# Query projection split by contraction half, last context rows broadcast by DMA, and a reordered first stage of scores in an fp32 transformer block

**Profile.** How to read it: one execution, slowest core, us unless ns; L and a number is a source line. 1 busy time by engine, 2 the same in 40 slices (tenths; PEclk the granted TensorE clock), 3 DMA queues, 4 the chain that set the end, 5 groups by cost and what they waited for, 6 DMA issues and landing times.

```text
span 116.2 us, 2431 instructions; the slowest of 8 cores (114.5 to 116.2 us)
## 1 busy us (share of the span) xinstructions
PE 104.9 (90%) x938; PEld 92.8 (80%) x938; DVE 58.7 (50%) x163; ACT 62.4 (54%) x141; POOL 78.3 (67%) x76
## 2 busy tenths in 40 slices
PE   0998999968789999999999796999999999999990
PEld 0867998856667989888788683878989999999980
DVE  0601227867696877961114487457973444223431
ACT  4104009453364769897921299472738687664520
POOL 6500169999006979398999038999705999999800
PEclk9999999999999999999999999999999999999999
DMA  2999999999994000730199999930000850000001
GB/s 61 144 252 248 340 280 255 331 340 266 353 350 175 16 3 3 254 158 0 51 289 263 327 282 301 378 152 0 6 0 0 292 205 0 6 0 0 0 0 48
DMA packets 4853, 18.66 MB, mean 161 GB/s; under 512 B 997, under 2 KB 2282, under 8 KB 3178
## 3 DMA queue, kind: packets, MB, share of 16 engines
q1 hardware_dynamic: 4834, 18.51, 51.1%
q10 hardware_dynamic: 8, 0.00, 0.0%
HBM read 18.38 MB, written 0.13 MB: 159 GB/s over the span
## 4 chain that ended last, share of the span: by engine, by line
PE 70%; DVE 22%; issue 2%; ACT 2%; POOL 1%; POOLq 0%
PE ps L957 6%; PE ps L990 6%; PE ps L959 5%; PE ps L958 5%; PE ps L1238 4%; PE ps L1243 4%; PE ps L1237 4%; PE ps L1037 4%; PE ps L1077 4%; PE ps L965 3%; PE ps L978 3%; PE ps L1148 3%; DVE pr L786 3%; PE ps L1253 3%; PE ps L1091 3%; PE ps L1009 3%
## 5 line engine op out<-in xcount | busy, mean ns | idle before, releaser
L495 POOL TENSOR_TENSOR fw_l<-fw_raw,fw_h 128x768 fp32r<-128x768 f32 (+2 forms) x30 | 50.1, 1704 | 7.5 <-ACT fw_h L524 7.5
L524 ACT ACTIVATE fw_h<-fw_raw 128x768 fp32r<-128x768 f32 (+2 forms) x30 | 21.9, 791 | 0.0
L1237 PE MATMUL ps<-fw_h,x_h 128*128 128x384 f32 (+1 forms) x38 | 13.4, 354 | 0.2 <-ACT x_h L524 0.2
L931 DVE TENSOR_TENSOR hT_l<-ps,hT_h 128x384 fp32r<-128x384 f32 (+1 forms) x10 | 5.3, 530 | 16.3 <-ACT hT_h L524 16.2
L1238 PE MATMUL ps<-fw_l,x_h 128*128 128x384 f32 (+1 forms) x38 | 12.7, 335 | 0.0
L965 PE MATMUL ps<-ident 128*128 128x128 f32 x60 | 9.2, 301 | 2.9 <-POOL sel L438 2.9
L965 PEld LDWEIGHTS ps<-ident 128*128 128x128 f32 x60 | 8.5, 211 | 3.6 <-POOL sel L438 2.9
L566 ACT ACTIVATE ps<-ps,mx 128x257 f32<-128x257 f32 x16 | 7.1, 445 | 7.3 <-DVE mx L777 4.5
L667 ACT ACTIVATE sg<-ps,lnt 128x384 f32<-128x384 f32 (+1 forms) x10 | 5.4, 554 | 8.0 <-PE ps L1243 6.2
L1243 PE MATMUL ps<-fw_h,x_l 128*128 128x384 f32 (+1 forms) x38 | 9.7, 337 | 0.0
L461 POOL TENSOR_TENSOR cn_h<-cn,zero 128x512 fp32r<-128x512 f32 x4 | 4.2, 1038 | 7.5 <-PE ps L959 7.3
(11 more groups left out here) (154 smaller groups left out, 252.0 us busy)
## 6 DMA issues: line engine op xcount, KB each, us to landing
fw_raw<-in_ffn SPq DMA_DIRECT2D x9, 1152.0 KB, 12.7
ct<-in_ctxT SPq DMA_DIRECT2D x4, 258.0 KB, 10.5
wq<-in_wqT SPq DMA_DIRECT2D x1, 1024.0 KB, 8.1
wk<-in_wk SPq DMA_DIRECT2D x2, 512.0 KB, 10.0
cn<-in_ctx SPq DMA_DIRECT2D x4, 256.0 KB, 10.8
wv<-in_wvT SPq DMA_DIRECT2D x1, 1024.0 KB, 15.9
wo<-in_woT SPq DMA_DIRECT2D x1, 1024.0 KB, 19.7
lw<-in_lwT SPq DMA_DIRECT2D x1, 1024.0 KB, 22.2
```

The lines of the kernel that those rows point to most:

```text
L495: nc.gpsimd.tensor_tensor(fw_l[s][:, w], fw_raw[s][:, w], f32(fw_h[s][:, w]), ALU.subtract).then_inc(fw_low, 1)
L524: return nc.scalar.activation(dst, src, ACT.Identity)
L1237: mm(dst, x3_h[:, kc, :], weights(fw_h, kc), start=kc == 0, stop=False)
```

**Timings so far.**

| | before |
|---|---|
| time, median of 3 runs | 117.78 us (117.73 to 118.27) |
| profiled execution, its time | 117.9 us |
| profiled execution, span of the slowest core | 116.2 us |
| spans of the 8 cores | 114.5 to 116.2 us |
| TensorE busy, share of the span | 104.9 us, 90% |
| VectorE, ScalarE, GpSimd busy | 58.7, 62.4, 78.3 us |
| chain that ended last | PE 70%, DVE 22%, issue 2%, ACT 2%, POOL 1% |
| granted TensorE clock, mean | 1.00 (2.4 GHz) on the slowest core |

**Reference program.**

```python
# x: (32, 32, 256), ctx: (32, 257, 256); per core 4 batches = 128 rows of x
h = layernorm(x)
q = h @ Wq.T + bq                 # 16 heads of 64
k = ctx @ Wk.T + bk
v = ctx @ Wv.T + bv
att = softmax(q @ k.T / 8)        # per head, over 257 keys
x = x + (att @ v) @ Wo.T + bo
h = layernorm(x)
x = x + linear_attention(h)       # 16 heads of 16, softplus features, causal
h = layernorm(x)
x = x + moe(h) + shared_swiglu(h) # 8 experts, top 2, width 352
```

**Change tried.**

- `keep_warm` at the start issues 9 filler products instead of 4, and waits only for the identity.
- The last row of each context is no longer loaded once, spread over the partitions by TensorE and copied by ScalarE; one DMA for each context writes it to all 128 partitions, in the load queue behind that context.
- The query weights are loaded in two halves of the contraction. The projection runs over the first half for all eight blocks of 128 outputs, then over the second, into eight PSUM banks.
- The load order changes: half of the key weights, the transposed context 0, the other half; the query bias goes through ScalarE's queue.
- The four folds follow each other. The two steps of the scores' bias stand between the fp32 scores of context 0, and VectorE's maxima no longer hold up the low parts.
- GpSimd splits the transposed context 3 ahead of context 2.

```diff
-SCORES_IN = ((0, 0), (0, 1), (1, 0), (0, 2), (0, 3), (1, 1), (1, 2), (1, 3))
...
-WARM = {"start": 4, "norm": 8, "features": 7, "mask": 1, "halves": 1, "divide": 3, "copy": 2, "center": 4}
+WARM = {"start": 9, "norm": 8, "features": 7, "mask": 1, "halves": 1, "divide": 3, "copy": 2, "center": 4}
...
-        sel4 = sb("sel4", [NB, NB, P])
+        ones_row = sb("ones_row", [1, P])
...
-        last_rows = sb("last_rows", [NB, D])
...
-        LAST_BANK = (4, 5)
-        Q_BANK = (1, 2)
+        Q_BANK = (4, 0)
         FOLD_BANK = (((4, 5), (6, 7)), ((1, 2), (3, 0)))
-        QB_BANK = 0
+        QB_BANK = 7
...
-            return t + 1 if b == 0 else QT + 2 * (b - 1) + t // 2 + 1
+            return max(t, 1) if b == 0 else QT + 2 * (b - 1) + t // 2
...
             sp.dma_start(x[:], a["x"]).then_inc(ld["x"], 16)
-            sp.dma_start(wq[:], a["wqT"]).then_inc(ld["wq"], 16)
-            sp.dma_start(bq_sb[:], a["bq"]).then_inc(ld["bq"], 16)
-            for i in range(2):
+            for kc in range(KC):
+                sp.dma_start(wq[:, kc], a["wqT"][:, kc]).then_inc(wq_ld[kc], 16)
+
+            def load_wk(i):
                 w = slice(4 * i, 4 * i + 4)
                 sp.dma_start(wk[:, w], a["wk"][:, w]).then_inc(wk_ld[i], 16)
-            sp.dma_start(bk_sb[:], a["bk"]).then_inc(ld["bk"], 16)
...
             def load_ct(b):
...
+            def spread_last(b):
+                sp.dma_start(cn_last[:, b], a["ctx"][b, NK - 1].partition_broadcast(P)).then_inc(cn_ld[b], 16)
+
+            load_wk(0)
             load_ct(0)
+            load_wk(1)
+            sp.dma_start(bk_sb[:], a["bk"]).then_inc(ld["bk"], 16)
             load_ct(1)
             load_cn(0)
+            spread_last(0)
             load_ct(2)
             load_cn(1)
+            spread_last(1)
+            load_ct(3)
             load_cn(2)
-            load_ct(3)
+            spread_last(2)
             load_cn(3)
+            spread_last(3)
             sp.dma_start(fw_raw[0][:], a["ffn"][:, 0:FW]).then_inc(fw_ld[0], 16)
             sp.dma_start(wv[:], a["wvT"]).then_inc(ld["wv"], 16)
             sp.dma_start(bv_sb[:], a["bv"]).then_inc(ld["bv"], 16)
@@ -434,9 +434,7 @@
             st.link(nc.gpsimd.memset(ident[:], 0.0))
...
-            st.link(nc.gpsimd.memset(sel4[:], 0.0))
-            st.link(nc.gpsimd.affine_select(out=sel4[:], in_=sel4[:], compare_op=ALU.not_equal, fill=1.0,
-                                            base=0, pattern=[[-1, NB], [0, P]], channel_multiplier=1))
+            st.link(nc.gpsimd.memset(ones_row[:], 1.0))
...
             def split_cn(b):
-                pool.wait_ge(cn_ld[b], 16)
+                pool.wait_ge(cn_ld[b], 32)
...
             keep_last(0)
             split_ct(1)
-            pool.wait_ge(last_copied, 2)
             split_cn(0)
             split_ct(2)
             split_cn(1)
+            split_ct(3)
             split_cn(2)
-            split_ct(3)
             split_cn(3)
             pool.wait_ge(ld["gate"], 16)
             split(gate_h[:], gate_l[:], gate[:], gate_ready, 0)
...
-            act.dma_start(last_rows[:], a["ctx"][:, NK - 1, :]).then_inc(ld["last"], 16)
+            act.dma_start(bq_sb[:], a["bq"]).then_inc(ld["bq"], 16)
...
-            for i in range(2):
-                act.wait_ge(last_made, i + 1)
-                copy(cn_last[:, 2 * i:2 * i + 2, :], ps[:, LAST_BANK[i], :].rearrange("p (b d) -> p b d", d=D)
-                     ).then_inc(last_copied, 1)
...
             fold_copies(0, 0)
             fold_copies(0, 1)
             fold_copies(1, 0)
-            exp(0, 0)
-            exp(0, 1)
             fold_copies(1, 1)
-            exp(0, 2)
-            exp(0, 3)
+            exps(0)
...
             dve.wait_ge(ld["bq"], 16)
             for i in range(2):
                 dve.wait_ge(q_made, i + 1)
-                V.tensor_tensor(q[:, 4 * i:4 * i + 4, :], bank3(Q_BANK[i], 4),
+                V.tensor_tensor(q[:, 4 * i:4 * i + 4, :], ps[:, Q_BANK[i]:Q_BANK[i] + 4, 0:P],
                                 bq_sb[:, 4 * i:4 * i + 4, None].broadcast_to([P, 4, P]), ALU.add
                                 ).then_inc(q_ready, 1)
 
...
                 dve.wait_ge(qb_made, 2)
-                V.tensor_copy(qb[:], ps[:, QB_BANK, P:P + NB * QT].rearrange("p (b t) -> p b t", t=QT)
-                              ).then_inc(qb_ready, 1)
+                made = ps[:, QB_BANK, P:P + NB * QT].rearrange("p (b t) -> p b t", t=QT)
+                st.link(V.tensor_scalar(qbs[:], made, SCALE, None, ALU.mult))
+                V.scalar_tensor_tensor(qb_left[:], made, -SCALE, qbs[:], ALU.mult, ALU.add).then_inc(qb_ready, 1)
                 dve.wait_ge(qb_ready, 2)
-                st.link(V.tensor_scalar(qbs[:], qb[:], SCALE, None, ALU.mult))
-                st.link(V.scalar_tensor_tensor(qb_left[:], qb[:], -SCALE, qbs[:], ALU.mult, ALU.add))
...
-            def maximum(b, t):
-                top = ps[:, S_BANK + t, NKP + 2:NKP + 3]
-                dve.wait_ge(scores_made, made(b, t))
-                st.link(V.tensor_reduce(top, ps[:, S_BANK + t, 0:NK], AX.X, ALU.max))
-                V.scalar_tensor_tensor(mx[:, b, t:t + 1], top, -SCALE, qb_left[:, b, t:t + 1], ALU.mult, ALU.add
-                                       ).then_inc(bias_ready, 1)
+            def top_score(b, t):
+                dve.wait_ge(scores_made, QT * b + t + 1)
+                st.link(V.tensor_reduce(ps[:, S_BANK + t, NKP + 2:NKP + 3], ps[:, S_BANK + t, 0:NK], AX.X, ALU.max))
+
+            def exp_bias(b, t, n):
+                tt = slice(t, t + n)
+                V.scalar_tensor_tensor(mx[:, b, tt], ps[:, S_BANK + t:S_BANK + t + n, NKP + 2], -SCALE,
+                                       qb_left[:, b, tt], ALU.mult, ALU.add).then_inc(bias_ready, 1)
...
             fold_low(0, 0, 0)
             fold_low(0, 0, 1)
+            fold_low(0, 1, 0)
+            fold_low(0, 1, 1)
+            fold_low(1, 0, 0)
             dve.wait_ge(qb_made, 1)
             V.tensor_copy(qb_heads[:], ps[:, QB_BANK, 0:P]).then_inc(qb_ready, 1)
-            fold_low(0, 1, 0)
-            fold_low(0, 1, 1)
+            fold_low(1, 0, 1)
+            top_score(0, 0)
+            fold_low(1, 1, 0)
+            top_score(0, 1)
             query_bias()
-            maximum(0, 0)
-            fold_low(1, 0, 0)
-            maximum(0, 1)
-            fold_low(1, 0, 1)
+            exp_bias(0, 0, 2)
+            fold_low(1, 1, 1)
+            top_score(0, 2)
+            exp_bias(0, 2, 1)
             normalize(0, 0)
             normalize(0, 1)
-            maximum(0, 2)
-            fold_low(1, 1, 0)
-            maximum(0, 3)
-            fold_low(1, 1, 1)
+            top_score(0, 3)
+            exp_bias(0, 3, 1)
             normalize(0, 2)
             normalize(0, 3)
             for b in range(NB):
-                for k in range(KT):
-                    probs_low(b, k)
-                    if b + 1 < NB:
-                        maxima(b + 1, k)
+                if b == 0:
+                    maxima(1, 0)
+                probs_low(b, 0)
+                if 0 < b < NB - 1:
+                    maxima(b + 1, 0)
+                probs_low(b, 1)
                 if b + 1 < NB:
+                    maxima(b + 1, 1)
                     for t in range(QT):
                         normalize(b + 1, t)
 
...
-            pe.wait_ge(masks, SELECT)
+            pe.wait_ge(masks, IDENT)
             keep_warm(WARM["start"], 3)
-            pe.wait_ge(ld["last"], 16)
-            for i in range(2):
-                for b in (2 * i, 2 * i + 1):
-                    ins = mm(ps[:, LAST_BANK[i], (b - 2 * i) * D:(b - 2 * i + 1) * D], sel4[:, b, :], last_rows[:],
-                             start=True, stop=True)
-                ins.then_inc(last_made, 1)
             transpose_rows(ROWS_BANK[0], xn, xn_ready, 0, xT_made)
 
             pe.wait_ge(xT_ready["scalar"], 1)
             pe.wait_ge(xT_ready["vector"], 1)
-            pe.wait_ge(ld["wq"], 16)
-            for i in range(2):
-                for j in range(4):
-                    w = slice((4 * i + j) * P, (4 * i + j + 1) * P)
-                    for kc in range(KC):
-                        ins = mm(ps[:, Q_BANK[i], j * P:(j + 1) * P], wq[:, kc, w], xT[:, kc, :],
-                                 start=kc == 0, stop=kc == KC - 1)
-                ins.then_inc(q_made, 1)
+            for kc in range(KC):
+                pe.wait_ge(wq_ld[kc], 16)
+                for hp in range(HP):
+                    ins = mm(ps[:, Q_BANK[hp // 4] + hp % 4, 0:P], wq[:, kc, hp * P:(hp + 1) * P], xT[:, kc, :],
+                             start=kc == 0, stop=kc == KC - 1)
+                    if kc == KC - 1 and hp % 4 == 3:
+                        ins.then_inc(q_made, 1)
...
-                if g == 0 and dt == 0:
-
-                    pe.wait_ge(last_copied, 2)
-                if g and dt:
-
-                    pe.wait_ge(qb_ready, 2)
...
 
```

(89 more changed lines are left out.)

**Effect.** The kernel now needs 3.6% less time.

| | before | after |
|---|---|---|
| time, median | 117.75 us (117.62 to 118.27) | 113.76 us |
| ratio to before | | 0.9641, 95% interval 0.9582 to 0.9700 |
| span, slowest core | 116.2 us | 112.3 us |
| spans of the 8 cores | 114.5 to 116.2 us | 109.8 to 112.3 us |
| TensorE busy | 104.9 us (90%) | 103.0 us (92%) |

The kernel is 3.6% faster by the ratio; the medians lie 4.0 us apart. The cores now lie 2.5 us apart instead of 1.7. Ratios, and the gains that are worked out from them, leave out executions over 1.5% above the fastest of their kernel, in most of which one die or both ran at a lower granted clock; medians are over all executions (after: 113.33, 113.39, 114.13 and 122.63 us), but for the last experiment, of which the two undisturbed times are given.

What follows compares the result with a forecast made beforehand. The prediction took the kernel to be bound by a serial TensorE start until about 16 us. Its terms, -4.2 - 2.0 + 0.5 = -5.7 us, gave 112.1 us, range 110.3 to 115.0.

Steps and rivals of the forecast that it cites:

- The direction: Whole kernel: faster by over 0.5%, chance 0.92; within 0.04, slower 0.04.
- -4.2 us for the start: Kernel start up to the folds: without the spreading of rows, folds start at about 12.0 instead of 16.2 us.
- -2.0 for the reordered stage of folds and scores behind it: Behind the folds' start: folds back to back and moved bias bring the second context's probabilities forward another 2 us.
- +0.5 for the added load of broadcast rows: DMA queue: 0.5 MB of broadcast rows gives back about 0.5 us.
- The rows are ready near 7.4 us instead of 9.7: Kernel start: nine fillers end at 6.3 us, so the transposed rows are ready near 7.4 instead of 9.7.
- The first half of the query weights lands near 6.8 us: Query weight load: half of the bytes was estimated to land near 6.8 us; all had landed at 9.3.
- The 32 passes take nearly 0.13 us each: Query projection: with dense fillers ahead, passes go from 0.20 to nearly 0.13 us, 4.2 us in all, ending near 11.7.
- The prediction's own second case: TensorE at the start: if only the clock stays low, the time is 114.5 us.
- its likeliest case: Whole kernel: all terms hold and the time is 112.1 us.
- the rival that the forecast named: Context loads: broadcast rows land late, GpSimd's splits slip and hold every product, about 118.4 us; chance of slower 0.04.

Runs made afterwards that it cites:

- the last experiment: The changed kernel with six more fillers between transposes and projection, and only the first half of the query weights loaded and used twice: 112.42 and 112.62 us.

**Why the prediction was right, and which of its terms were not.**

The prediction was 112.1 us in a range of 110.3 to 115.0, against 117.78; measured were 113.76, 3.6% faster. The direction holds and the time lies in the range; the gain is 4.0 us where 5.7 were forecast. The sum was made of -4.2 us for the start (TensorE's first long product, the query projection, ends earlier, and with it the folds begin earlier), -2.0 for the reordered stage of folds and scores behind it and +0.5 for the added load of broadcast rows. The largest term was off by 3.1 us; the width of the range, and small errors the other way in the two other terms, kept the time inside.

**The main cause.** Two parts add up. The new order of the first stage of scores, put alone into the kernel before, gave 115.23 us: 2.6 us of gain, a ratio of 0.9782 (0.9764 to 0.9799). The new start with the old order of the stage gave 116.61 us: 1.5 us by the ratio of 0.9872 (0.9810 to 0.9933). The larger part is the order. Four folds back to back, the bias between the fp32 scores and the maxima that go with them, changed together, cut what comes behind the folds' start from 99.7 to 100.3 us to 97.2 to 97.6, on each of the eight cores alike. Between the folds and the last transposed probabilities of context 1 TensorE had waited 2.3 us in four pieces for VectorE's probabilities and 0.4 us for their low part; it waits 0.6 us now. That is 2.1 of the 2.6 us. Which of the three parts of the order did how much was not tried.

**The start was oversized: -4.2 us forecast, -1.1 us on the slowest core.** This is the step that failed. Three things were put into that term.

- *The rows are ready near 7.4 us instead of 9.7.* This held, and even came early: the second transposed half was copied at 6.9 us. Eighteen filler passes took 4.2 us.
- *The first half of the query weights lands near 6.8 us, because it is half of the bytes.* It landed between 5.6 and 8.3 us on the eight cores, and at 8.3 on the slowest one. Half of the bytes did not take half of the time: the whole megabyte had landed 6.2 to 8.5 us after its issue in the kernel before, and one half took 4.4 to 7.1. The mean over cores fell from 7.4 to 5.7 us, and the time is that of the last core.
- *The 32 passes take nearly 0.13 us each because dense fillers stand ahead of them.* On five cores they did (2.02 us for sixteen, or 3.92 for all). On the slowest core all 32 took 6.60 us, where 6.41 had been needed before. The prediction read three paces, 0.26, 0.20 and 0.13 us, from lengths divided by numbers. By the starts of single passes there are two, 0.213 and 0.112 us, and 0.20 was a mixture of them. In the kernel before, the projection begins at the slow pace on every core and turns fast somewhere between 12.0 and 15.2 us, last on the slowest. After, the pace turned inside the fillers on four cores, ahead of the projection on a fifth, and at 10.4, 10.7 and 14.3 us on the other three. So on the slowest core the turn came only 0.9 us earlier than before, which is most of its 1.1 us.

What TensorE does up to the start of the projection moves this turn. With six more fillers between the transposes and the projection every core ran it at the fast pace, and it took at most 3.81 us where no wait stood between its halves. With four fillers at the start instead of nine every core began it slowly and needed 5.2 to 6.7 us. The slowest core had idled for 1.8 us between its fillers and the weights. But the length of the idle time alone does not sort the cores of one execution: under the same nine fillers one core that idled 0.75 us ran half of its passes slowly, and one that idled 1.27 us, whose pace had turned inside the fillers, ran none.

The page of the profile prints a granted clock of 1.00 for the first 15 us of this run, whatever the pace. The clock behind the two paces shows where it is printed: with the query weights in one load, one core's granted clock was 0.50 (1.2 GHz) from 10 to 12 us, with passes 0.213 us apart, and 1.00 (2.4 GHz) from 12.5 us, with passes 0.112 us apart. The Trainium skill, "TensorE: Matmul & The Clock Gate", Part 1 (The HAM clock gate), says that the gate looks at activity on a timer that doesn't start with the kernel, so that the slow matmuls at a start differ in number from run to run. By that rule cores of one execution may differ with the same program; the traces agree: under the same nine fillers the pace turned at 4.9 us on one core, whose fillers ended at 5.40, and on four others only after their fillers, which ended at 5.80.

A further limit was the landing of the key weights: six of the eight cores waited 0.7 to 1.7 us for them, and no core started its folds before 12.31 us.

The prediction's own second case, 114.5 us if only the clock stays low, was nearer to what the slowest core did than its likeliest case.

**The pace alone brought nothing measurable.** Six fillers in the gap mended the pace on all cores, and the time stayed at 113.53 us. On two cores the folds then waited until the key weights landed, at 13.5 and at 14.0 us, and another core lost 2 us at 72 to 80 us, where its granted clock was 0.50 (1.2 GHz) from 75.4 to 78.7 us. The fillers' number at the start made no measurable difference (113.72 us with four). The time is the maximum over eight cores, and each cause sets a different one: with the landing, the pace and a late dip in turn, mending one moves the maximum by a fraction. With the second half of the query weights not loaded either (0.5 MB less ahead of the key weights; that kernel leaves half of the weights out, so part of its q is other numbers and it only measures time), no core waited for key weights and the time was 112.42 and 112.62 us, near the forecast. So the part of the gain that didn't come needed the pace and an earlier landing together, as far as two executions, in neither of which a core's clock fell late, can show it.

**The split of the query weights did pay**, by about 1 us: in one load, with all the rest of the change, the kernel took 114.63 us (ratio 0.9742, 0.9688 to 0.9795, against 0.9641, 0.9582 to 0.9700, with the split; the intervals just meet). The projection then starts at 7.9 to 9.3 us, a good part of its passes are slow on every core, and the folds start 1.3 us later at the median of the cores.

**The stage was undersized: -2.0 us forecast, -2.5 measured.** The chain said it as it was: the last transposed probabilities of context 1 went from 36.41 to 32.80 us, of which 1.1 is the start of the folds and 2.5 the stage; the spans differ by another 0.3 behind that point. Of the stretch between these two points TensorE had idled 2.7 us and idles 0.7 now; the other 0.5 us is a shorter busy time, whose cause was not traced. Folding all four first delays the first probabilities (from 8.1 us behind the folds' start to 9.35), but the fourth comes 1.7 us earlier (from 13.5 to 11.8), and it is the fourth that context 1 waits for.

**The term of +0.5 us for the broadcast rows wasn't paid.** GpSimd waited 0.4 us for them once on the slowest core, and TensorE waited for the split contexts on none. So the rival that the forecast named, GpSimd's splits of the contexts slipping behind these loads and holding every product for a time of 118.4 us, didn't come near.

**What moves along does.** From 33 us on the two traces run in parallel: the probabilities of context 3 stand 3.61 us earlier, as those of context 1 do, and the span is 3.9 us shorter.

Open: why the same first load lands 2.6 us later on one core than on another was not tried; taking bytes out of the queue did not remove it. What makes the granted clock fall late on one core and not on the others was not tried either.

**What to carry to other kernels.**

Where several cores run the same program and the slowest one counts, read each core's start and not only that of the slowest: list, core by core, when the first long matmul stage begins, what it waited for, and how long one pass took. Read the starts of single passes too, since a group's mean hides a pace that changes inside it. A serial start has several walls (rows, first weights, pace, next weights) that lie within a microsecond or two of each other; a sum that takes one away is worth only the distance to the next, on the worst core. An order of work that shortens the chain behind such walls paid the same on every core here, and it can be read off one trace: look for the product that the next stage waits for, here the fourth of four, and not for the first.

**What the runs showed of the hardware.**

- Recorded passes of fp32 products of 128 x 128 by 128 columns, in the projection and the fillers, start 0.213 us or 0.112 us apart. Where the granted clock was printed as 0.50 (1.2 GHz), in the kernel with the query weights in one load, they were 0.213 apart, and at 1.00 (2.4 GHz) 0.112. At the start of these executions 1.00 is printed even where they are 0.213 apart.
- After 4.2 us of dense fillers five of eight cores had the full pace, and a core that then idled for 1.8 us and two that idled for 1.5 and 0.75 us had not; all eight had it where fillers stood in the gap too.
- A wait of 1.98 us behind the folds was followed by a granted clock of 0.50 for over 6 us in the run with the new start and the old order of the stage. What came behind the folds' start was 103.7 us on that core and 99.6 to 101.3 on the others. The Trainium skill, "TensorE: Matmul & The Clock Gate", HAM oscillation, tells of matmul groups that find the clock low behind each wait for a DMA; the trace agrees, here with a wait for GpSimd, and with waits for a DMA where the query weights came in one load: 0.50 at the start of the projection of a core that had waited 2.62 us.
- The first load of 512 KB behind x took 4.0 to 8.0 us from issue to landing over cores and runs, and a load of twice the size 6.2 to 8.5.
